# Signing the last quarter of each adjacency tile on VectorE instead of ScalarE

### What is the reference?

```python
def layer(h, adj, W, a):            # layer 0 uses W.T, layer 1 uses W
    Wh = h @ W
    src, dst = Wh @ a[:64], Wh @ a[64:]
    e = leaky_relu(src[:, None] + dst[None, :], 0.2)
    scores = jnp.where(adj > 0, e, -9e15)
    return elu(jax.nn.softmax(scores, axis=1) @ Wh)

h = jnp.maximum(layernorm(x), 0.0); x = x + layer(h, adj, W0, a0)
h = jnp.maximum(layernorm(x), 0.0); x = x + layer(h, adj, W1, a1)
```

### What was edited?

Of each tile's four parts ScalarE signs the first three. VectorE signs the last one, in `stream` ahead of the search in that tile, as plus or minus a half; the six planes that weigh that part have twice the weight, and the padding of that part is minus a half. The last part has a semaphore of its own, `last_signed`, on which its reload and its six planes wait.

```diff
+LAST_PART = PARTS - 1
...
             def load(p, b, slots, before):
...
-                        if past(p, 2 - c):
-                            sp.wait_ge(signed[c], (of_c(p, c) - 2) * PARTS + part + 1)
+                        if past(p, 2 - c) and part == LAST_PART:
+                            sp.wait_ge(last_signed[c], of_c(p, c) - 1)
+                        elif past(p, 2 - c):
+                            sp.wait_ge(signed[c], (of_c(p, c) - 2) * LAST_PART + part + 1)
...
-                    pool.tensor_scalar(planes[k], ident[:, :], float(2 ** k), None, ALU.mult).then_inc(planes_ready, 1)
+                    pool.tensor_scalar(planes[k], ident[:, :], float(2 ** k * (2 if k >= LAST_PART * PER_PART else 1)), None, ALU.mult).then_inc(planes_ready, 1)
...
             def sign(p, b):
                 for c in tiles_of(p):
-                    for part in range(PARTS):
+                    for part in range(LAST_PART):
...
                     for k in range(PLANES):
-                        if k % PER_PART == 0:
-                            pe.wait_ge(signed[c], (of_c(p, c) - 1) * PARTS + k // PER_PART + 1)
+                        if k == LAST_PART * PER_PART:
+                            pe.wait_ge(last_signed[c], of_c(p, c))
+                        elif k % PER_PART == 0:
+                            pe.wait_ge(signed[c], (of_c(p, c) - 1) * LAST_PART + k // PER_PART + 1)
...
-                    dve.memset(signs[c][:, part * SPAN + PART:(part + 1) * SPAN], -1.0)
+                    dve.memset(signs[c][:, part * SPAN + PART:(part + 1) * SPAN], -0.5 if part == LAST_PART else -1.0)
...
+            def sign_last(p, c):
+                part = slice(LAST_PART * PART, PARTS * PART)
+                dve.wait_ge(adj_landed[c][LAST_PART], of_c(p, c) * 16)
+                if past(p, 2 - c):
+                    dve.wait_ge(coded[c], of_c(p, c) - 1)
+                dve.tensor_scalar(signs[c][:, LAST_PART * SPAN:LAST_PART * SPAN + PART], ring[c][:, part], 0, 0.5,
+                                  ALU.is_gt, ALU.subtract).then_inc(last_signed[c], 1)
+
             def stream(p, b, slots, before):
                 for c in tiles_of(p):
+                    sign_last(p, c)
                     dve.wait_ge(coded[c], of_c(p, c))
                     stand_alone(dve, 2)
                     search(p, c)
```

More of the change, by code:

```diff
@@ L218, in build @@
         signed = [sem(f"signed{c}") for c in range(2)]
+        last_signed = [sem(f"last_signed{c}") for c in range(2)]
         coded = [sem(f"coded{c}") for c in range(2)]
@@ L351, in load_dense @@
                 if l == 0:
-                    sp.wait_ge(signed[0], PARTS * (PAIRS - 1))
+                    sp.wait_ge(signed[0], LAST_PART * (PAIRS - 1))
+                    sp.wait_ge(last_signed[0], PAIRS - 1)
                 else:
@@ L356, in load_dense @@
                 if l == 0:
-                    sp.wait_ge(signed[1], PARTS * PAIRS)
+                    sp.wait_ge(signed[1], LAST_PART * PAIRS)
+                    sp.wait_ge(last_signed[1], PAIRS)
                 else:
```

### What does the profiler show before the change?

The page is one execution under the profiler, slowest core; times in us unless marked ns, Lnnn a source line. Parts: engine busy times, 40 slices in busy tenths (PEclk is TensorE's granted clock), DMA queues, the critical chain, the costliest instruction groups (busy, mean ns, idle before and its releaser), DMA issues.

```text
span 1248.8 us, 17246 instructions
## 1 busy us (share of the span) xinstructions
PE 771.6 (62%) x4134; PEld 576.0 (46%) x4134; DVE 705.5 (56%) x2403; ACT 618.9 (50%) x524; POOL 662.5 (53%) x662
## 2 busy tenths in 40 slices
PE   0564567667676776776767655970422567947766
PEld 0431446345445454544434335960422456835555
DVE  4264545565656566665656568743234345576575
ACT  2865545777787868877777745650202011100011
POOL 2726764654453534424242433036778777777772
PEclk9876778889887878868686777795666768778888
DMA  8899779999999999999999992064000000100011
GB/s 239 168 394 393 301 295 363 353 374 406 406 409 409 406 413 406 412 411 411 411 410 414 411 406 111 29 71 149 11 11 11 12 12 14 25 15 14 12 28 38
DMA packets 89498, 299.18 MB, mean 240 GB/s; under 512 B 50452, under 2 KB 53361, under 8 KB 55908
## 3 DMA queue, kind: packets, MB, share of 16 engines
q1 hardware_dynamic: 71652, 289.70, 60.8%
q0 software_dynamic: 17792, 8.87, 3.9%
HBM read 301.97 MB, written 6.50 MB: 247 GB/s over the span
## 4 chain that ended last, share of the span: by engine, by line
issue 25%; DMA 19%; POOL 16%; PE 16%; DVE 11%; DVEq 4%; POOLq 4%; ACT 4%; SPq 1%; ACTq 0%
POOL both_G L419 16%; DMA ring<-in_adj 15%; PE psS L805 7%; PE psT L822 4%; DMA both_G<-table,slot_idx 4%; ACT both_signs L570 2%; DVEq L977 2%; PE psW L789 1%; DVE code L976 1%; PE psW L745 1%; DVE at_code L978 1%; POOLq L471 1%; POOLq L459 1%; POOLq L442 1%; DVE ring L956 1%
## 5 line engine op out<-in xcount | busy, mean ns | idle before, releaser
L570 ACT ACTIVATE both_signs<-ring,minus_half 128x2048 bf16<-128x2048 int32 x252 | 489.3, 1994 | 55.3 <-DMA ring<-in_adj 50.2
L419 POOL DMA_INDIRECT both_G<-table,slot_idx x372 | 396.3, 1065 | 144.1 <-issue 138.8
L805 PE MATMUL psS<-prod,ident 128*128 128x128 f32 x1200 | 209.1, 354 | 132.3 <-DVE prod L1135 132.3
L805 PEld LDWEIGHTS psS<-prod,ident 128*128 128x128 f32 x1200 | 201.7, 266 | 144.6 <-DVE prod L1135 119.1
L419 POOL DMA_INDIRECT both_G<-table,quad_idx x184 | 209.3, 1137 | 56.6 <-issue 56.6
L822 PE MATMUL psT<-both_signs,both_G 128*128 128x342 bf16 x882 | 173.5, 344 | 77.5 <-ACT both_signs L570 76.4
L558 ACT ACTIVATE pexp<-e 128x48 f32<-128x48 f32 (+3 forms) x51 | 12.5, 246 | 361.9 <-DVE e L1120 361.9
L822 PE MATMUL psT<-both_signs,own_planes 128*128 128x342 bf16 x630 | 129.4, 346 | 63.5 <-ACT both_signs L570 63.4
L430 POOL COPY slot_idx<-lists 128x24 uint32 (+1 forms) x38 | 13.2, 348 | 276.6 <-DVE counts L1058 222.3
L822 PEld LDWEIGHTS psT<-both_signs,both_G 128*128 128x128 bf16 x882 | 85.6, 105 | 156.4 <-ACT both_signs L570 88.2
L1112 DVE TENSOR_TENSOR z<-both_G,wh 128x24 f32<-128x24 f32 (+4 forms) x51 | 11.5, 226 | 212.6 <-POOLq L415 212.5
(11 more groups left out here) (159 smaller groups left out, 1008.3 us busy)
## 6 DMA issues: line engine op xcount, KB each, us to landing
ring<-in_adj SPq DMA_DIRECT2D x252, 1024.0 KB, 14.3
ring<-in_adj SPq DMA_DIRECT2D x2, 4096.0 KB, 15.0
ring<-scores SPq DMA_DIRECT2D x8, 1024.0 KB, 10.2
both_G<-table,slot_idx POOLq DMA_INDIRECT x372
table<-wh SPq DMA_DIRECT2D x8, 528.0 KB
both_G<-table,quad_idx POOLq DMA_INDIRECT x184
xs<-in_x SPq DMA_DIRECT2D x4, 512.0 KB, 6.8
y<-acc SPq DMA_DIRECT2D x2, 512.0 KB
```

Source lines behind the costliest of these rows:

```text
L419: pool.indirect_dma_start(out=G[b][:, k * ROW:(k + 1) * ROW], out_offset=None, in_=tabs[l], in_offset=bass.IndirectOffsetOnAxis(ap=idx[:, ...
L570: act.activation(signs[c][:, part * SPAN:part * SPAN + PART], ring[c][:, part * PART:(part + 1) * PART], ACT.Sign, bias=minus_half[:, :]). ...
L805: done = pe.matmul(psS[b][:, 0:tiles * F], ident[:, :], terms[:, k * tiles * F:(k + 1) * tiles * F], start=(k == 0), stop=(k == slots - 1))
```

### What were the times without the change?

| | |
|---|---|
| time, median of 3 | 1243.9 us (1242.83 to 1247.6) |
| the profiled execution | 1250.5 us, its span 1248.8 us |
| busy of the span | PE 771.6 us (62%), DVE 705.5 (56%), POOL 662.5 (53%), ACT 618.9 (50%) |
| signs on ScalarE (L570) | 252 of 1994 ns, 489.3 us |
| 156 to 312 us | DMA share 0.93, 358 GB/s; of 156 us DVE 86.32 busy, ACT 100.70, PE 105.13, POOL 86.93 |
| 312 to 687 us | DMA share 1.02, 410 GB/s; of 375 us DVE 233.64 busy, ACT 294.51, PE 267.05, POOL 148.22 |

### Did it help?

Run time went up by 4.1%.

The changed kernel takes 1295.05 us, the median of four runs (1292.31 to 1299.54), against 1244.55 of the kernel before: a ratio of 1.0407, with a 95% interval of 1.0378 to 1.0436, or 50.5 us more. The prediction said 1270, 1252 to 1288. The profiled execution took 1299.54 us.

The account below looks back on a forecast made before the run. The prediction took the loading (20.5 us a pair) and a TensorE-VectorE ring (20.26 us a turn) as bounds. Losses of 24 us in nine turns, 3 us after 480 us and none before 290 us sum to 27: 1270 us, 1252 to 1288.

Parts of the forecast that it names:

- the loading: While a layer's adjacency streams in: eight parts of 1 MB per pair of tiles at 410 GB/s, some 20.5 us a pair.
- a ring of dependences: Chain of waits between TensorE and VectorE from 300 to 480 us; one turn took 20.26 us without slack.
- sparing ScalarE buys nothing: ScalarE is on neither the loading nor the ring of dependences, so what it is spared was to gain no time.
- What a turn gains: First tile's pass 1.1 us, six planes 1.05, lengths 0.5, handovers 0.2: about 2.9 us added to each turn.
- Nine turns with 16 slots: About nine turns were to take 23 us each and lose 2.7 us each against the loading: 24 us.
- which takes the addition: Before 290 us the gathers set the pace; VectorE's idle 4.35 us a turn was to absorb the added work.
- The late turns: Some twelve pairs after 480 us, with 24 products for 32: ring about 21 us, 0 to 0.5 us lost each, 3 us.
- The strongest way to the other side: No loss: weighing ends early enough in most turns, the ring hides under the loads; about 1245 us; within 0.5% chance 0.09.

### Why the direction was right and the size was not

The change costs 50.5 us, about twice the 26 that were forecast (1270 against 1243.9). The main cause is where the first tile's pass stands. VectorE comes to it only after the weighing of the turn before, and TensorE, in its own fixed order, holds the slot sums until the pass, six planes and the turned lengths are through. With only the second tile's quarter signed on VectorE the kernel took 1246.5 us, as before; with only the first tile's it took 1296.0, the whole loss; with both signed, but the first tile's pass moved ahead of the weighing, 1256.1. The place alone is worth 39 us of the 50.5.

**What bounds the kernel.** The prediction named two limits of almost the same pace, the loading and a ring of dependences (slot sums, planes, search, lists and weighing, each waiting for the one before), and said that sparing ScalarE buys nothing. That held: ScalarE is 126 us less busy, and no time came of it.

**What a turn gains.** Forecast were 2.9 us: a pass of 1.1, six planes of 1.05, lengths and handovers. The pass takes 1.22 us; the planes take 1.89, at a low clock after TensorE has stood idle. The slot sums start 3.6 us after the weighing instead of at once. They then take some 5 us instead of 6.4, which gives part of it back. Stretches of the kernel after show TensorE's granted clock (the last number but two, as a share of 2.4 GHz) ahead of the planes, in them, in the slot sums and in the second tile's planes:

```profile
424.00:429.40 5.40, 0.00 (x0) 0.00 (x0) 4.89 (x13) 1.76 (x1) 1.98 (x2) 0.52 1.02 400
429.45:431.30 1.85, 1.85 (x7) 0.76 (x8) 0.00 (x0) 0.00 (x0) 0.00 (x0) 0.50 0.70 186
431.80:436.88 5.08, 5.08 (x35) 5.02 (x35) 4.45 (x15) 0.24 (x1) 0.90 (x2) 0.74 1.00 423
436.88:440.42 3.54, 3.54 (x26) 2.36 (x25) 0.23 (x1) 3.28 (x3) 2.93 (x3) 1.00 1.02 433
```

The same slot sums before:

```profile
440.65:447.08 6.43, 6.43 (x34) 6.37 (x35) 3.70 (x15) 1.86 (x2) 1.70 (x3) 0.57 1.02 424
```

After 8.26 us of idling the six planes run wholly at the lower level, 1.2 GHz; the slot sums behind them then run at 0.74 granted, where before they had 0.57. Nine turns with 16 slots (317.9 to 523.1 us) took 22.8 us each, forecast 23, against 20.2 before. That this came so close was luck, as a longer delay ahead of the slot sums and shorter slot sums nearly cancelled. From the ninth gather to the first slot sums with 24 products the loss was 26.5 us, forecast 24.

**Where it missed: "which takes the addition".** This is the step that failed. Before 290 us, the prediction said, the gathers set the pace and VectorE's idle 4.35 us a turn takes the addition, so nothing is lost there. The stage lost 15.0 us, the largest part of the 23.5 by which the loss of 50.5 exceeds the forecast's sum of 27. About 2.3 fall on the first turn, where VectorE's first count is later (GpSimd copies the first lists, ahead of its first gathers, at 86.34 instead of 84.08). The other 12.8 arise between the first list copy and the ninth, which took 213.1 us instead of 200.3. There the idle time was the wrong thing to look at, for two reasons:

- The gathers themselves became slower. A gather issue that overlaps a signing pass took 1.86 us on average, 39 of 39 over 1.3 us, one that overlaps neither signing nor weighing 1.00 (from the timeline of the kernel after, 60 to 790 us). The kernel before, given one unneeded pass of this kind for each tile, took 1256.3 us; given as long a MAX8 instead, 1245.9. So VectorE's time is free there, and the kind of pass costs some 10 us. Between the first list copy and the ninth, the same 111 issues took 129.1 us with that pass instead of 119.0, and the stretch 207.5 us, 7.2 more than before.
- The ring, about 23 us a turn, caught up with the gathers' own turn. With the first tile's pass alone GpSimd waited for VectorE's counts in five turns between 190 and 330 us, before in two, and its ninth turn began 9.6 us late. The 111 issues took only 121.2 us there, and yet the stretch 207.5 us, again 7.2 more.

The two nearly add: 7.2 and 7.2 us, and 12.8 with both. With the first tile's pass moved ahead of the weighing, which takes its delay out of the ring, the stretch took 207.7 us, so the gathers' share alone was left. These are single profiled executions; that of the kernel with the MAX8 took 199.4 us for this stretch, so a microsecond means little.

The page "SBUF — State Buffer" of the Trainium skill, section "Who interferes with whom", has the rule for the slower gathers: a VectorE pass that reads its one input by both ports holds the port pair it shares with GpSimd for the whole instruction, and descriptors of gathers wait; an operation with one SBUF input outside that mode does not contend. The traces agree: 2.06 us under the pass, 1.00 under MAX8, which takes the same 1.22 us for half as many numbers.

**The late turns.** Forecast was a loss of 3 us after 480 us; it was 9, twelve turns of 21.0 us (252.2 us) against 20.3 (243.2). The forecast set a ring of 21 against loads of 20.5 in all of them; but before, the first two of these turns had run at 19.1 and 18.4 us, faster than the loads. The first three of the twelve lost 6.6 of the 9 us.

**The strongest way to the other side**, a ring that hides under the loads, did not come: the loading fell from 410 to 383 GB/s between 312 and 687 us. It is what happened when the pass was moved: a turn of 20.3 us, at 405 GB/s from 290 to 500 us.

What stays open: with the first tile's pass alone the twelve late turns took 256.8 us, more than the 252.2 with both passes. So the 5.5 us by which that kernel was ahead at the ninth gather were nearly lost again, and it came out as slow as the whole change. Why those turns were slower is not settled.

### What carries over to other kernels?

When work moves from an idle engine to another that runs in order, look at what stands ahead of it in the new engine's order, and at what the next engine, also in order, holds back until it is done; the operation's own 1.2 us was free in one place and became 3.6 us a turn in another. An engine's idle time is no proof that a stage takes more work: a second cycle may be just as long, and the added operation may slow the engine that sets the pace, as the pass here slowed the gather issues. Where a step has to be added, put it where a wait already covers both it and what hangs on it.

### What did the runs show of the hardware?

- A gather issue on GpSimd of 1.00 us became up to 2.06 us when VectorE's one-input pass over 2048 numbers (1.22 us) ran at the same time, for int32 to bf16 and for float32 in place alike; with a MAX8 of the same 1.22 us it stayed at 1.00 to 1.03 where no weighing ran as well.
- A gather issue under the weighing, a float32 product of two inputs, was stretched too: in the kernel before, 20 such issues took 1.43 us on average, up to 2.34.
- TensorE's clock was granted at 0.50 in six planes after 8.26 us of idling, which took 1.89 us; six at 1.00 granted took 1.05 in the kernel before. The slot sums right behind the slow planes took 5.1 us at 0.74 granted, where without planes right ahead of them they took 6.4 at 0.57.
